# Six tiles of looked-up columns for VectorE and ScalarE instead of five, with earlier copies and later turns

## The diff under test

The tiles looked up by VectorE and ScalarE become six, three each; VectorE copies twelve chunks a superstep instead of eight, two in each of steps 0 to 3 and one in each of steps 4 to 7. The turns stand in steps 6, 8 and 10, two tiles at a time, in place of 4 (two tiles), 7, 8 and 10; the tiles belong to groups 7, 9 and 10. VectorE's load of the list for a step's first chunk moves ahead of that step's flush, and in step 0 the chunk itself does as well. GpSimd gathers 59 tiles a superstep in place of 60. The sixth tile's buffer lies in the unused end of `dstT`.

```diff
--- before.py
+++ after.py
@@ -62,17 +62,18 @@
     COL0 = 3
     BUILD = COL0 - 1
     SP_TILE = (8, GT - 1)
-    COL_TILES = ((5, GT - 2), (5, GT - 1), (8, GT - 2), (9, GT - 1), (10, GT - 1))
+    COL_TILES = ((7, GT - 2), (7, GT - 1), (9, GT - 2), (9, GT - 1), (10, GT - 2), (10, GT - 1))
     OFF_POOL = (SP_TILE,) + COL_TILES
     ROW_B = 4 * D
     LOADS = 32
     CHUNKS = P // LOADS
 
 
-    DVE_TILES, ACT_TILES = (0, 3), (1, 2, 4)
+    DVE_TILES, ACT_TILES = (0, 2, 4), (1, 3, 5)
+    DVE_STEPS = ((0, 1), (2, 3), (4, 5), (6, 7), (8,), (9,), (10,), (11,))
     DVE_CHUNKS = [(i, c) for i in DVE_TILES for c in range(CHUNKS)]
     ACT_CHUNKS = [(i, c) for i in ACT_TILES for c in range(CHUNKS)]
-    TURNS = ((4, (0, 1)), (7, (2,)), (8, (3,)), (10, (4,)))
+    TURNS = ((6, (0, 1)), (8, (2, 3)), (10, (4, 5)))
     NEV = len(TURNS)
     NCT = len(COL_TILES)
     FUSE = 3
@@ -166,11 +167,12 @@
         gath_late = hT_mem[:, late:late + (SG - GS) * GT * D].rearrange("p (j t d) -> p j t d", t=GT, d=D)
         assert late + (SG - GS) * GT * D <= HALVES * N
 
-        gT = [early[:, i * D:(i + 1) * D].rearrange("p (h e) -> p h e", h=HALVES) for i in range(len(COL_TILES))]
+        gT = [(early[:, i * D:(i + 1) * D] if i < 5 else dstT[:, EB * P - D:EB * P]).rearrange("p (h e) -> p h e", h=HALVES)
+              for i in range(len(COL_TILES))]
         stage_h = [early[:, i * D:(i + 1) * D] for i in range(STAGES)]
-        assert max(STAGES, len(COL_TILES)) * D <= 5 * NW
+        assert max(STAGES, len(COL_TILES) - 1) * D <= 5 * NW
         col_act = dstT[0:1, 0:NAC * LOADS].bitcast(I32)
-        assert (NAC + NDC) * LOADS <= EB * P
+        assert (NAC + NDC) * LOADS + D <= EB * P
         xr = sb("xr", [REST_N, D])
         col_dve = dstT[0:1, NAC * LOADS:(NAC + NDC) * LOADS].bitcast(I32)
         bn = sb("bn", [P, CR, 6])
@@ -1254,14 +1256,18 @@
                                         p_sum[j % MS][:, 0:KB * WIN].rearrange("p (c w) -> p c w", c=KB),
                                         ALU.add).then_inc(s_flush, 1)
 
-            def copy_columns(s, n):
+            def load_list(s, n):
 
                 if n == 0:
                     hold(dve, s_colsd, (s - COL0) * (16 * len(DVE_TILES)) + 16 * len(DVE_TILES))
-                i, c = DVE_CHUNKS[n]
                 _, at = nc.values_load_multi_w_load_instructions(
                     col_dve[0:1, n * LOADS:(n + 1) * LOADS], engines=[mybir.EngineType.DVE], min_val=0, max_val=N - 1,
                     skip_runtime_bounds_check_because="the copy that uses it checks its own bounds")
+                return at
+
+            def copy_columns(n, at):
+
+                i, c = DVE_CHUNKS[n]
                 for k in range(LOADS):
                     if k % FUSE == 0:
                         for a in at[k:k + FUSE]:
@@ -1304,6 +1310,10 @@
                     if first and j == SG - 1:
                         make_M(s + 1, 0)
                         flush(s, j, off[j])
+                    chunks = DVE_STEPS[j] if with_columns(s) and j < len(DVE_STEPS) else ()
+                    listed = load_list(s, chunks[0]) if chunks else None
+                    if chunks and j == 0:
+                        copy_columns(chunks[0], listed)
                     if not first:
                         flush(s, j, off[j])
                         if groups == SG and j == SG - 2:
@@ -1318,8 +1328,10 @@
                             dve_norm(dve, q, s - 1, P)
                         if j == SETTLED + q * APART + 3:
                             dve_result(dve, q, s - 1, P, w_gamma)
-                    if with_columns(s) and j < NDC:
-                        copy_columns(s, j)
+                    if chunks and j:
+                        copy_columns(chunks[0], listed)
+                    for n in chunks[1:] if listed is not None else ():
+                        copy_columns(n, load_list(s, n))
                     if groups < SG and j in (1, 2):
 
                         dve_sum(dve, j - 1, s - 1, P, w_beta)
```

## The program it belongs to

```python
h = relu(layernorm(x))
W = einsum('rb,bio->rio', comp, basis)
msgs = einsum('ni,rio->nro', h, W)[src, etype]
agg = segment_sum(msgs, dst)
z = gelu(agg + h @ loop_w + h_bias + h)
out = x + layernorm(z) * gamma + beta
```

## Baseline

| what | before |
|---|---|
| time, median of 3 runs | 2076.41 us (2073.7 to 2078.95) |
| the profiled execution: its time, its span | 2077.86 us, 2076.0 us |
| TensorE matmul busy | 1248.3 us (60%) |
| VectorE busy | 1224.7 us (59%) |
| ScalarE busy | 1190.8 us (57%) |
| GpSimd busy | 1412.3 us (68%) |
| GpSimd waiting for TensorE's groups | 182.1 us, 44 times |
| VectorE's column copies (L1270) | 5376, which is 21 supersteps x 8 chunks x 32 |
| ScalarE's column copies (L945) | 8064, which is 21 x 12 x 32 |
| chain that ended last | PE 32%, DVE 28%, issue 18%, DVEq 10%, POOL 6%, ACT 4% |

### Its profile

The page is one execution under the profiler, slowest core; times in us unless marked ns, Lnnn a source line. Parts: engine busy times, 40 slices in busy tenths (PEclk is TensorE's granted clock), DMA queues, the critical chain, the costliest instruction groups (busy, mean ns, idle before and its releaser), DMA issues.

```text
span 2076.0 us, 49754 instructions
## 1 busy us (share of the span) xinstructions
PE 1248.3 (60%) x7975; PEld 1152.2 (55%) x7975; DVE 1224.7 (59%) x7041; ACT 1190.8 (57%) x8670; POOL 1412.3 (68%) x1508
## 2 busy tenths in 40 slices
PE   2486766646655566566555674656556655566467
PEld 1475666545654565455555564556455655565456
DVE  6963165656556566665665556655656555656563
ACT  5733255755656547566565575664655756647563
POOL 7777777767667667676676676766766667667670
PEclk9998888877787788777877887778877877788778
DMA  9636544333333333333333333333433333333331
GB/s 340 213 106 178 159 124 121 109 104 108 105 105 114 99 104 109 106 108 104 106 114 97 110 105 103 111 104 104 113 101 113 99 106 116 97 105 109 104 107 31
DMA packets 114705, 242.46 MB, mean 117 GB/s; under 512 B 30295, under 2 KB 64866, under 8 KB 114448
## 3 DMA queue, kind: packets, MB, share of 16 engines
q0 software_dynamic: 71312, 194.78, 32.8%
q1 hardware_dynamic: 41876, 39.06, 5.9%
q10 hardware_dynamic: 1260, 6.40, 0.8%
HBM read 227.31 MB, written 12.81 MB: 116 GB/s over the span
## 4 chain that ended last, share of the span: by engine, by line
PE 32%; DVE 28%; issue 18%; DVEq 10%; POOL 6%; ACT 4%; DMA 1%; ACTq 0%; SPq 0%; POOLq 0%
PE p_sum L709 23%; DVE early L1270 17%; DVEq L1262 8%; POOL gath L590 5%; PE p_out L659 5%; DVE typ_comp L1134 3%; DVE here L1148 2%; DVE acc L1253 2%; PE p_out L731 2%; ACT early L945 1%; PE p_out L652 1%; DMA early<-h_table 1%; PE p_out L650 1%; DVE y_nt L1080 1%; DVE typ_is L1129 1%
## 5 line engine op out<-in xcount | busy, mean ns | idle before, releaser
L590 POOL DMA_INDIRECT gath<-h_table,src_now x1420 | 1346.4, 948 | 601.9 <-issue 419.5
L709 PE MATMUL p_sum<-M,gath 128*128 128x128 f32 x6400 | 902.9, 310 | 195.0 <-DVE M L1158 75.9
L709 PEld LDWEIGHTS p_sum<-M,gath 128*128 128x128 f32 x6400 | 885.4, 225 | 218.5 <-issue 100.6
L945 ACT COPY early<-hT 128x2 f32 x8064 | 787.4, 191 | 318.3 <-issue 318.3
L1270 DVE TENSOR_TENSOR early<-hT,p_wide 128x2 f32<-128x2 f32 x5376 | 433.9, 154 | 290.2 <-issue 290.2
L731 PE MATMUL p_out<-ident,early 128*128 128x128 f32 x210 | 57.1, 391 | 561.2 <-DVE early L1270 451.0
L731 PEld LDWEIGHTS p_out<-ident,early 128*128 128x128 f32 x210 | 32.5, 192 | 573.5 <-issue 571.4
L1253 DVE TENSOR_TENSOR acc<-acc,p_sum 128x256 f32 x269 | 112.6, 418 | 394.5 <-PE p_sum L709 388.4
L1158 DVE TENSOR_TENSOR M<-here,p_wide 128x768 f32<-128x768 f32 x269 | 256.5, 954 | 9.2
L659 PE MATMUL p_out<-basis_sb,acc 128*128 128x256 f32 (+1 forms) x784 | 182.4, 387 | 0.6 <-DVE acc L1253 0.6
L659 PEld LDWEIGHTS p_out<-basis_sb,acc 128*128 128x128 f32 (+1 forms) x784 | 152.6, 195 | 23.1 <-DVE acc L1253 0.8
(11 more groups left out here) (111 smaller groups left out, 617.9 us busy)
## 6 DMA issues: line engine op xcount, KB each, us to landing
gath<-h_table SPq DMA_DIRECT2D x2688, 1.0 KB
gath<-h_table,src_now POOLq DMA_INDIRECT x1420, 2.8
hT<-in_x SPq DMA_DIRECT2D x8, 768.0 KB, 10.5
h_table<-hT ACTq DMA_DIRECT2D x8, 768.0 KB, 7.5
x_nt<-in_x SPq DMA_DIRECT2D x48, 128.0 KB
h_nt<-h_table SPq DMA_DIRECT2D x48, 128.0 KB
early<-h_table SPq DMA_DIRECT2D x48, 128.0 KB, 3.4
out<-y_nt SPq DMA_DIRECT2D x48, 128.0 KB, 1.9
```

The source lines that it names most:

```text
L590: pool.indirect_dma_start(to, None, table, bass.IndirectOffsetOnAxis(ap=index, axis=0)).then_inc(semaphore, 16)
L709: last = nc.tensor.matmul(p_sum[j % MS][:, half * P:(half + 1) * P], rows_at(s, j)[:, t, half * P:(half + 1) * P], M[:, j % MS, t, :, :].r ...
L945: done = nc.scalar.copy(gT[i][:, :, e:e + 1], hT[:, :, bass.ds(at[k], 1)])
```

## Measured

The edit cost 6.9% of the run time.

The changed kernel takes 2219.98 us (2218.66 to 2221.98, 4 runs) against 2077.5 us: a ratio of 1.069, with a 95% interval of 1.0671 to 1.0708. The profiled execution spans 2217.2 us. The forecast of 2036 us had the wrong sign.

The account below looks back on a forecast made before the run. The middle loop's 21 passes, where VectorE and TensorE take turns at being late, were taken as the place of effect. 15.1 - 10 - 3 - 5 + 1 = -1.9 us a pass, -40 us in all: 2036 us, between 1990 and 2085.

Parts of the forecast that it names:

- the price of a list load: Ahead of each VectorE chunk in the middle loop: 1.24 us of list load, on top of 2.54 us for the chunk.
- the saving from moving it: List load issued ahead of the flush runs under M's 0.95 us: seven steps at some 0.7 us, 5 us a pass.
- the 15.1 us for four chunks: Cost a pass of four more chunks on VectorE, at 3.78 us each with the list load.
- the forecast (-1.9): Predicted change of a pass of the middle loop: 1.9 us shorter, -40 us in all; chance of faster 0.74.
- copies of the four chunks: Copying of the four chunks added to VectorE, at 2.54 us a chunk without its list load.
- later turns and earlier first chunk: Hard waits in steps 4 and 8 go; first chunk fills the gap at a pass's head: 10 and 3 us, less 1.
- The waits that were to go: VectorE's hard waits of 2.72 and 3.98 us for groups behind the turns in steps 4 and 8, and shorter later waits.
- 10 at the two turns: Steps 4 and 8: 6.7 and 7.3 us from last copy to next flush's end, against 1.7 ordinarily; about 10 us saved.
- 3 elsewhere: First chunk ahead of the flush fills the gap at a pass's head, later flushes wait less: about 3 us, an estimate.
- 1 taken back: TensorE takes back an estimated 1 us a pass in steps 5 to 7.
- strongest counter-case: List load hides nothing, half the waits for TensorE return: pass grows about 4 us, 2160 us; chance of any slowdown 0.18.
- its lost gather: The gather GpSimd loses in a pass: worth nothing, since GpSimd already waits for TensorE.

## Review

### Why the prediction was wrong

(A step is one group of a superstep, a pass one superstep of the loop. A chunk is 32 looked-up columns that VectorE copies one by one, after its sequencer has loaded the list of their 32 node numbers into registers. M is the matrix that VectorE builds for a group, a flush its adding of a group's result, and a turn TensorE's transposing of looked-up tiles.)

**The main cause.** The change gives VectorE four more chunks a pass, and their list loads stand open on VectorE, which now sets the pace of the loop. With these four loads alone left out (the copies kept, on the step's first list) the kernel took 2012 us instead of 2220 us: 208 us, 9.9 us in each of 21 passes, and more than the whole slowdown of 142 us. With the sixth tile taken out again altogether and the late turns kept it took 1968 us, so the tile with its four chunks costs 252 us, 12.0 us a pass. The late turns with early copies, measured by the same run against the kernel before, give back 109 us, 5.2 us a pass.

**The step that failed: the price of a list load, and the saving from moving it.** The prediction took the idle time of 1.24 us ahead of a chunk for the length of the load; from it came 5.0 of the 15.1 us for four chunks, and a saving of 0.7 us in each of seven steps, because a load issued ahead of the flush could run under M. But 1.24 us was only what stuck out. The loads themselves stand in both traces, on VectorE's sequencer (count, then shortest, median and longest in ns), first before, then after:

```profile
L1262 DVEq TENSOR_LOAD <-dstT x168: 2097/2102/2564, 279.8 to 2002.7; - x168
L1263 DVEq TENSOR_LOAD <-dstT x252: 2095/2102/2120, 277.2 to 2146.5; - x126
```

So a load takes 2.10 us in the median of either kernel. In the kernel before it was already running under the end of M and under the flush, here around the chunk of step 2, in the timeline and in the chain:

```profile
1042.98 0.95 DVE L1158 TENSOR_TENSOR M<-here,p_wide 128x768 f32<-128x768 f32 x1
...
1043.85 0.42 DVE L1253 TENSOR_TENSOR acc<-acc,p_sum 128x256 f32 x1
```

```profile
1043.23 1.04 DVEq L1262
1044.27 1.10 issue
1045.51 2.54 DVE early L1270 x32
```

The load began 0.25 us into M, and 1.04 us of it lay under M and the flush. At the head of a pass, where only the last 0.2 us of a flush ran ahead of it, the same chain shows it nearly whole, with 2.12 us of idle time ahead of the chunk:

```profile
1031.96 2.12 DVEq L1262
1034.26 2.46 DVE early L1270 x31
```

Two errors follow from this one misreading:

- The load ahead of the flush could hide no more than it did already. It hides under M; the flush, which had covered another part of it, now has to wait for it. The predicted saving of 5 us a pass was nothing: with the load moved back behind the flush the kernel took 2220.4 us, against 2220.0.
- The second chunk of a step has nothing to hide its load under: behind copies of 80 ns each all of it shows, 2.12 us instead of 1.24. By this price four chunks cost 3.5 us a pass more than forecast; by the run without the four loads it is 4.9 us (9.9 against 5.0).

The two are 9.9 us a pass by the runs, against 8.7 us between the forecast (-1.9) and the result (+6.8). What the other terms of the sum measured, each by leaving that part out:

| part of the sum | forecast, us a pass | measured, us a pass |
|---|---|---|
| lists of the four added chunks | +5.0 | +9.9 |
| list load ahead of the flush | -5 | 0.0 |
| copies of the four chunks (measured: with the rest of the sixth tile) | +10.2 | +2.1 |
| later turns and earlier first chunk (10 and 3, less 1) | -12 | -5.2 |
| sum | -1.9 | +6.8 |

The right column adds up by construction, and another order of leaving parts out could divide it otherwise. It shows that the last two terms were mis-sized as well, one too dear by 8 us and the other too good by 7 us; that the two nearly cancel is luck.

The Trainium skill's page "Advanced Engine Details and Errata", section "Sequencer and Instruction Queues", says that the sequencer pushes engine instructions into a queue, starts control instructions itself, and that other engine instructions can be read and queued meanwhile. The trace agrees that what was queued ahead of a load goes on while it runs: 1.24 us are left open behind M and a flush, 1.44 us behind M alone, and 2.12 us behind copies. No run here shows the last part: a flush placed behind a load began 1.44 us after M, which is after the load's end.

**The copies were priced right as work, and cost less than that.** A second chunk's copying takes the forecast 2.54 us; the column copies' busy time grew by 188 us, 8.9 us a pass, for four chunks. But once the four list loads are left out, these copies and the rest of the sixth tile cost only 44 us (2012 against 1968 us), 2.1 us a pass. In the kernel with five tiles VectorE waits 164.6 us for ScalarE, in the one with six tiles and no second lists 51.3 us: much of the copying seems to fall into that waiting, which was not tested by itself.

**The waits that were to go, went; the time gained was less than half.** Forecast were 12 us a pass (10 at the two turns, 3 elsewhere, 1 taken back). In the change whole TensorE's 451 us of waiting for a chunk are gone, and VectorE's waiting for TensorE fell by 217 us, 10.4 us a pass. With five tiles, and so no more chunks than before, it fell by 224 us as well (354.9 to 131.3), so it was not the longer work of VectorE that hid these waits. But that kernel gained only 109 us, 5.2 us a pass: VectorE's waiting for ScalarE in the layer's normalization grew from 19.9 to 164.6 us, 6.9 us a pass, a term that the prediction did not have. In the change whole it is 42.1 us.

**The other side was named, with too low a time.** The prediction's strongest counter-case was that the list load hides nothing and half of the waits come back, at 2160 us. The first half came true. The waits for TensorE hardly came back (10.4 us a pass stayed away); in their place stood the longer loads of the second chunks, which nothing hid.

**GpSimd.** That its lost gather is worth nothing fits: GpSimd waited 182.1 us for TensorE's groups before and 355.1 us after, so it had time to spare in both.

What was not tried is the sixth tile with its lists loaded where VectorE has long queued work or waits anyway, as in steps 8 to 10; whether it pays there stays open. The share of each part in the 109 us of the late turns (later turn, other groups, doubled chunks at the head) was not taken apart either.

### What to carry to other kernels

The idle gap in front of an instruction is what is left of a sequencer's work after hiding, not its length; before a price is put on one more of it, find the same work with nothing queued in front (here the first chunk of a pass), read the sequencer's own rows (2.10 us here, behind a gap of 1.24), or add the sequencer's row of the chain to the gap. Moving such work earlier gains only where it comes to lie under more queued work than it had. When two engines wait for each other, taking a hard wait away and loading more onto the engine that caused it are two changes: here the first alone was worth 5% of the time before and the second, on top of it, cost 12%, and only apart could both be seen.

### What the runs showed of the hardware

- Loading 32 numbers from SBUF into VectorE's registers takes 2.10 us of its sequencer (median 2102 ns of 168 loads before and of 252 after; after, all lie between 2095 and 2120 ns); with copies in front, 2.12 us of it show as idle time. It is not a fixed price a number: the loop's load of 11 numbers (L1291) takes 1.31 us in the median, so 21 more numbers cost 0.80 us, 38 ns each. The Trainium skill's page "DMA: Bandwidth & Descriptors", section "Latency and other measured facts", gives a floor of about 600 ns for a `tensor_load`; the trace agrees, with 559 ns for VectorE's one load of a single number (L1244).
- Copies of 128x2 elements at register-held addresses follow each other every 80 ns on VectorE (2.54 us for 32, though one is shown as 153 ns) and every 98 ns on ScalarE (3.12 us for 32, one shown as 190 ns).
